# Self-waits for drains on GpSimd, an earlier square on ScalarE and three moved quantizer steps on VectorE

## What was changed

Three edits. On GpSimd, four drains in the tiles become waits on semaphores that the instruction ahead raises. On ScalarE, the square of the gated `o` moves ahead of the copy of the first convolution of the slot. On VectorE, place 0 of the quantizer moves from ahead of `v_meansq` to behind `v_hn`, place 3 from ahead of the first half of `v_U` to behind it, and place 4 from there to behind the second `v_S`.

```diff
@@ pool_slot
-            e.tensor_scalar(out=rl[:], in0=zz[:], scalar1=0.0, scalar2=None, op0=ALU.max)
-            e.drain()
+            e.tensor_scalar(out=rl[:], in0=zz[:], scalar1=0.0, scalar2=None, op0=ALU.max).then_inc(s_pz, 1)
+            e.wait_ge(s_pz, g + 1)
...
-            e.tensor_tensor(out=bP[:], in0=rl[:], in1=bL[:], op=ALU.add)
-            e.drain()
+            e.tensor_tensor(out=bP[:], in0=rl[:], in1=bL[:], op=ALU.add).then_inc(s_pp, 1)
+            e.wait_ge(s_pp, g + 1)
...
             e.wait_ge(s_bb, g + 1)
-            e.drain()
+            e.wait_ge(s_gv, g + 1)
             pool_tri(e, t + 2)
...
-            e.tensor_tensor(out=lnv1[:, 4 + q:5 + q], in0=lnv1[:, 2 + q:3 + q], in1=negh[:, 0:1], op=ALU.pow)
-            e.drain()
+            e.tensor_tensor(out=lnv1[:, 4 + q:5 + q], in0=lnv1[:, 2 + q:3 + q], in1=negh[:, 0:1], op=ALU.pow).then_inc(s_lp, 1)
+            e.wait_ge(s_lp, t)
@@ v_slot
         v_round(e, t, 3, 0)
-        v_cap(e, t, 0)
         v_meansq(e, t - 1)
         v_round(e, t, 3, 1)
         v_round(e, t, 4, 0)
         v_ba(e, t)
         v_hn(e, t - 1)
+        v_cap(e, t, 0)
         v_round(e, t, 4, 1)
...
         v_W(e, t, 1)
+        v_U(e, t, 0)
         v_cap(e, t, 3)
-        v_U(e, t, 0)
-        v_cap(e, t, 4)
         v_OUT(e, t - 1, 0)
         v_S(e, t, 0)
         v_bn(e, t - 1, 0)
...
         v_S(e, t, 1)
+        v_cap(e, t, 4)
         v_bn(e, t - 1, 1)
@@ s_slot
         a_round(e, t, 2, 1)
+        a_sq(e, t - 1)
         a_conv(e, t, 0)
         a_round(e, t, 3, 0)
         a_kvk(e, t + 1)
-        a_sq(e, t - 1)
         a_round(e, t, 3, 1)
```

More of the change, by code:

```diff
@@ L80, in build_nc @@
     s_bx = sem("softplus_in")
+    s_pz = sem("p_relu_parts")
+    s_pp = sem("p_softplus")
+    s_lp = sem("p_rstd_pow")
     s_bl = sem("softplus_out")
```

## What the kernel has to compute

```python
mixed = silu(causal_conv4(x @ W_qkv.T)); q, k, v = split(mixed)
beta = sigmoid(x @ W_b.T)
g = -exp(A_log) * softplus(x @ W_a.T + dt_bias)
for t in tokens:                       # state S per head, 64 x 64
    S = S * exp(g[t])
    S = S + k[t] outer ((v[t] - S.k[t]) * beta[t])
    o[t] = S.q[t]
h = o * silu(x @ W_z.T)
h = h * rsqrt(mean(h * h, per head) + 1e-6) * norm_weight
x = layernorm(x + h @ W_out.T)
wq = clip(round(w / mean(abs(w))), -1, 1)      # three FFN weights
x = layernorm(x + bitlinear(silu(gate(x)) * up(x)))
```

## The kernel as it stood

| what | value |
|---|---|
| time, median of 3 runs | 2960.86 us (2960.64 to 2962.02) |
| the profiled execution's own time | 2958.61 us |
| span of its slowest core | 2957.1 us |
| spans of the 8 cores | 2928.7 to 2957.1 us |
| PE, PEld busy in the span | 89%, 52% |
| DVE, ACT, POOL busy in the span | 61%, 48%, 26% |
| chain that ended last: PE, SPq, DVE, issue, DMA, POOL | 69%, 9%, 7%, 6%, 4%, 3% |

### Profiler output for the unedited kernel

How to read it: one execution, slowest core, us unless ns; L and a number is a source line. 1 busy time by engine, 2 the same in 40 slices (tenths; PEclk the granted TensorE clock), 3 DMA queues, 4 the chain that set the end, 5 groups by cost and what they waited for, 6 DMA issues and landing times.

```text
span 2957.1 us, 79731 instructions; the slowest of 8 cores (2928.7 to 2957.1 us)
## 1 busy us (share of the span) xinstructions
PE 2634.9 (89%) x30918; PEld 1542.1 (52%) x30918; DVE 1816.1 (61%) x3057; ACT 1412.2 (48%) x1893; POOL 777.5 (26%) x726
## 2 busy tenths in 40 slices
PE   3888888888888888887639999999999999999998
PEld 2566666666656665655414444444444444444444
DVE  2267678887788778888845554554454454455453
ACT  1666677666667666656413333333333333333332
POOL 1354465555556555545310000000000000000000
PEclk7899999999999999998659999999999999999999
DMA  9223334443334434332540000000000000000000
GB/s 179 87 85 116 108 106 131 134 131 104 123 127 122 119 124 137 106 111 87 191 160 8 22 29 22 22 29 25 20 29 29 15 29 29 22 22 29 22 22 22
DMA packets 108732, 224.43 MB, mean 76 GB/s; under 512 B 48976, under 2 KB 61392, under 8 KB 107728
## 3 DMA queue, kind: packets, MB, share of 16 engines
q1 hardware_dynamic: 104480, 203.53, 20.4%
q0 software_dynamic: 3888, 15.80, 3.2%
HBM read 180.54 MB, written 46.14 MB: 77 GB/s over the span
## 4 chain that ended last, share of the span: by engine, by line
PE 69%; SPq 9%; DVE 7%; issue 6%; DMA 4%; POOL 3%; ACT 2%; DVEq 1%; POOLq 0%; ACTq 0%
PE Fp L1050 15%; PE Fp L1070 15%; PE Fp L1057 15%; SPq L473 8%; PE Gp L860 4%; PE Gp L717 3%; PE Fp L894 3%; POOL rsm L641 3%; PE Gp L734 3%; DMA hnfm<-hn 2%; PE Gp L789 2%; PE Gp L1038 2%; PE Fp L901 2%; PE Gp L747 1%; DVE hn L1242 1%
## 5 line engine op out<-in xcount | busy, mean ns | idle before, releaser
L1050 PE MATMUL Fp<-wg,xqfm 128*128 128x512 fp8e4 x2048 | 485.5, 380 | 1.3 <-ACT xqfm L1620 1.3
L1057 PE MATMUL Fp<-wu,xqfm 128*128 128x512 fp8e4 x2048 | 484.9, 380 | 0.0
L1070 PE MATMUL Fp<-wd,hqfm 128*128 128x512 fp8e4 x2048 | 447.2, 379 | 0.0
L1635 ACT ACTIVATE sil<-Fp,xsc 128x512 f32<-128x512 f32 x256 | 175.9, 687 | 562.0 <-PE Fp L1050 562.0
L1369 DVE SCALAR_TENSOR_TENSOR h<-Fp,xsc,sil 128x512 f32<-128x512 f32 x256 | 192.1, 750 | 371.7 <-PE Fp L1057 369.0
L698 POOL TENSOR_TENSOR lnv<-lnv,mhalf 128x1 f32<-128x1 f32 x32 | 17.6, 550 | 1403.0 <-DVE lnv L1409 1403.0
L1057 PEld LDWEIGHTS Fp<-wu,xqfm 128*128 128x128 bf16 x2048 | 200.8, 98 | 242.7 <-issue 1.9
L1070 PEld LDWEIGHTS Fp<-wd,hqfm 128*128 128x128 bf16 x2048 | 200.4, 98 | 241.4
L1050 PEld LDWEIGHTS Fp<-wg,xqfm 128*128 128x128 bf16 x2048 | 194.2, 98 | 207.3 <-issue 3.2
L717 PE MATMUL Gp<-xfm,wqkvT 128*128 128x256 bf16 x2048 | 253.4, 278 | 28.5 <-DVE wqkvT L1100 11.7
L717 PEld LDWEIGHTS Gp<-xfm,wqkvT 128*128 128x128 bf16 x2048 | 194.8, 100 | 60.9 <-issue 32.7
(11 more groups left out here) (178 smaller groups left out, 4374.9 us busy)
## 6 DMA issues: line engine op xcount, KB each, us to landing
wblk<-w SPq DMA_DIRECT2D x192, 512.0 KB, 5.7
x1t<-x SPq DMA_DIRECT2D x32, 512.0 KB, 5.0
x1s<-x1t SPq DMA_DIRECT2D x32, 512.0 KB, 2.9
x1g<-x1s SPq DMA_DIRECT2D x32, 512.0 KB, 3.2
out<-ot SPq DMA_DIRECT2D x32, 512.0 KB, 2.6
w8s<-w8o SPq DMA_DIRECT2D x96, 128.0 KB, 5.6
xfm<-xT POOLq DMA_DIRECT2D x15, 512.0 KB, 6.4
hnfm<-hn SPq DMA_TRANSPOSE x256, 2.7
```

The source lines that it names most:

```text
L1050: r = e.matmul(psg, lhsT=xqfm[:, xb + ic * 128: xb + (ic + 1) * 128], rhs=wg8[:, ic * INNER + cc * 512: ic * INNER + (cc + 1) * 512], star ...
L1057: r = e.matmul(psu, lhsT=xqfm[:, xb + ic * 128: xb + (ic + 1) * 128], rhs=wu8[:, ic * INNER + cc * 512: ic * INNER + (cc + 1) * 512], star ...
L1070: r = e.matmul(psolA if oc == 0 else psolB, lhsT=hqfm[:, kk * 128:(kk + 1) * 128], rhs=wd8[:, kk * 1024 + oc * 512: kk * 1024 + (oc + 1) * ...
L1635: e.activation(out=sil[:, (cc % 2) * 512:(cc % 2) * 512 + 512], in_=psg, func=AF.Silu, scale=xsc[:, 4 + 2 * (t % 2):5 + 2 * (t % 2)]).then ...
```

## Timing with the edit

The edit saved 1.5% of the run time.

The changed kernel takes 2915.47 us (median of 4 runs, 2913.05 to 2918.21) against 2960.75 us for the kernel before: ratio 0.9853, 95% interval 0.9834 to 0.9872, so 1.5% less. All ratios here leave out runs in which the cores of one die ran clearly longer at a lower clock; where such runs pulled up a median, the ratio is what counts.

A forecast was written before the change was run, and what follows sets the result against it. TensorE in the attention half was taken as held up by waits for the transposed `hn` (70.4 us) and the state update (33.3 us). Terms 13 - 8 + 3 gave 8 us less: 2953 us, between 2930 and 2975.

The forecast's parts named there:

- the drains are worth next to nothing: GpSimd's drains in the tiles: replacing them was given practically no gain and no number in the sum.
- the one long wait: TensorE's longest wait for the transposed `hn`, 25.9 of 70.4 us in 24 waits, taken as probably outside the steady tiles.
- The steady tiles: Attention half, 32 tiles: 13 us gained, 8 lost to the square, 3 gained from caps 3 and 4; 8 us less.
- `hn` should come 1.5 us earlier: Chain square, mean, power, `hn` in each tile: with VectorE's cap gone, power and `hn` come about 1.5 us earlier.
- the late store: Store of codes on SyncE's in-order queue ahead of the transposes: cap 0.7 plus issue 0.41 us, 1.1 us given back.
- the remainder of 0.4 us: What is left of the earlier `hn` after cap and store: about 0.4 us for each of 32 tiles, 13 us.
- TensorE's waits for `hnfm` and for the state update: Waits of 70.4 and 33.3 us: 13 us less from earlier transposes, perhaps 3 us less from moving caps 3 and 4.
- the square, put at up to 8 us: Square ahead of the convolution copy delays TensorE's next projection; absorbed in most tiles, up to 8 us in 8 others.
- The strongest way to a slower kernel: Late store eats the whole gain, square's delay lands on TensorE in about 24 tiles: 2985 us; slower had chance 0.25.
- the square's 1.07 us: Largest delay per tile of TensorE's next projection from the square standing ahead of the convolution copy.

## Looking back

### Why the prediction was wrong

I predicted 2953 us, from 2930 to 2975; it took 2915.47 us. Faster was right, the size was not.

**The step that failed** is the sentence "the drains are worth next to nothing". They are the main cause. With the four self-waits alone, the order left as it was, the kernel took 2932.85 us, ratio 0.9908 (0.9891 to 0.9925): some 27 of the 45 us. The prediction gave no number for it. For the steady tiles it would do: there the idle time ahead of `bX`, `gv` and the second `lnv` instruction is 0.25, 0.14 and 0.14 us on average from 100 us on. But the first one, in the slots that prepare the first tiles, held GpSimd's `bX` back for 34.36 us, until 72.75 us; without the drains `bX` ran at 36.65 us and the first output product came 25 us earlier. A drain on GpSimd waited until the loads that GpSimd had itself issued had landed (the last one at 72.1 us), though the instruction behind it read nothing of them. With the last two loads moved behind that instruction, the first drain ended at 57.2 us, 0.6 us after the landing of the loads then under way, and the next drain at 73.7 us, 0.2 us after that of the moved ones. The prediction's timeline began at 800 us and its waits at 100 us, behind the one long wait.

**The steady tiles** I put at 8 us; the new order alone, with drains, gained some 15 us (ratio 0.9949, 0.9930 to 0.9967). That the two lie near each other is luck: the terms came out otherwise, and the gain is not made of waits.

- `hn` should come 1.5 us earlier, of which the late store takes back 1.1. On the mean of 17 and 18 tiles on one core, `hn` starts 10.7 us after the gate's end instead of 12.4, 1.7 earlier, and the transposes start 2.6 us after `hn` instead of 1.4, 1.2 later. Both terms hold.
- Taking the remainder of 0.4 us times 32 tiles as time gained did not hold. TensorE's waits for `hnfm` and for the state update shrank by 15.8 and 12.3 us (I had put 13 and 3). But the square, put at up to 8 us, cost 29.5 us: the projection's wait for the convolution copy grew from 7.4 to 22.9 us, and the wait for the result of the last round from 10.8 to 24.8 us; both grew as much with the square moved alone (24.1 and 23.5). The wait for the sum of `o` grew from 8.4 to 21.4 us, and did so in every kernel with caps 3 and 4 moved (8.1 with the square alone). As a whole TensorE waited no less between its first and its last output product: 226.1 us after, 224.3 before, on the core that each page shows.
- What fell there is the time of the products themselves: the same products took 1093.1 us instead of 1110.6, at a granted clock of 0.94 instead of 0.93. My sum had no term for it. From `hn` of the 5th to `hn` of the 21st tile it is 671.6 us after and 673.0 before (means of the cores), almost no gain; the gain was made in the eight tiles from the 21st to the 29th, 341.8 us instead of 355.6, where the granted clock was 0.97 instead of 0.94 on those two cores.
- From slot 24 on every place of VectorE does both cap instructions, not one of them. Shorter caps or an earlier `U` do not carry the gain by themselves: with the caps moved alone those eight tiles took 356.0 us, with the square alone 356.4, with the square and caps 3 and 4 349.2, with the whole new order 343.2. Why the clock fell less there was not isolated.
- I added the parts as if they were independent. The caps alone made the kernel 0.73% slower (0.48 to 0.98%), the square alone changed nothing (1.0007, 0.9975 to 1.0039), together they gained 0.51%. With the caps alone, VectorE stood idle for 1.78 us in one tile, waiting for the square, where it had done the cap before.

The strongest way to a slower kernel was that the late store eats the gain and that the square's 1.07 us lands on TensorE in about 24 tiles. The second half came (27 waits, up to 1.2 us); the first did not: counted from the gate's end, the transposes start 0.5 us earlier than before, and even with the caps alone TensorE waited no longer for them (44.0 us; 44.5 us before, without the one long wait).

### What to carry to other kernels

Look at the first instances of a wait by themselves: a mean over the steady state says nothing of a drain behind freshly issued loads. On an engine that also issues DMAs, order two dependent instructions by a semaphore of their own, not by a drain. Before multiplying a wait by the number of tiles, look at what TensorE would wait for next: here its waits changed places and their sum stayed. And when several moves lie on one chain, test them together as well as apart: here one was worth nothing, the other was a loss, and the pair a gain.

### What the runs showed of the hardware

The drain is the first surprise: the GpSimd loads of `woutT` are booked for 0.58 us each and landed 49.4 to 57.3 us after their issue, the last at 72.1 us, and the drain behind them ended at 72.65 us: it lasted until they had landed, not until they were issued. The Trainium skill, "Perfetto Trace Analysis", section "DMA Instruction — SWDGE (GPSIMD)", says that the profile ends such a DMA when its descriptors are written, not when the data has moved; the trace agrees.

The second is how far VectorE's caps stretch beside GpSimd. The product of GpSimd that ran beside the cap at 809.55 us (2.65 us long) in the kernel before (timeline):

```profile
809.38 2.26 POOL L630 TENSOR_TENSOR Eb<-Eb,btri 128x512 bf16<-128x512 bf16 x2
```

The two cap groups of the kernel before, from 100 to 1540 us (busy us, mean ns, idle):

```profile
L1132 DVE TENSOR_SCALAR wcap<-wblk 128x1024 bf16<-128x1024 f32 x96 | 99.5, 1037 | 0.3 <-issue 0.3
L1126 DVE TENSOR_SCALAR w8o<-wcap 128x1024 fp8e4<-128x1024 bf16 x96 | 98.7, 1028 | 11.3 <-DMA w8s<-w8o 11.2
```

and the same groups after:

```profile
L1129 DVE TENSOR_SCALAR w8o<-wcap 128x1024 fp8e4<-128x1024 bf16 x96 | 66.9, 697 | 0.2 <-DVE wcap L1135 0.2
L1135 DVE TENSOR_SCALAR wcap<-wblk 128x1024 bf16<-128x1024 f32 x96 | 65.9, 686 | 0.3 <-issue 0.3
```

Together they take 65.4 us less for the same work. In that tile the cap began 0.17 us after GpSimd's two products and ended 0.56 us after them, at 812.20 against 811.64 us, as if its own 0.6 to 0.7 us came only then. The Trainium skill, "SBUF — State Buffer", section "SBUF: two separate sides", calls the port pair that VectorE and GpSimd share an exclusive lock, which a GpSimd instruction, or a VectorE instruction in a two-port mode, holds from its start to its end while the other waits. The times of this cap agree; in which mode it ran no row shows. The shorter caps alone are no gain, though: with the caps moved and the square left, they were nearly as short (0.71 and 0.88 us) in a slower kernel.
